# A graph network on one core: feature copy in 4-KB pieces, longer rings in the first convolution, overflow row kept on chip

## The edit

The copy is issued as two transfers whose pieces are 4 KB (eight rows), with an outer dimension of 32. In the first convolution three rings grow (node features 4 to 6, both results 3 to 6), ScalarE issues half of the window tables from tile 14 on, stores come one tile earlier in SyncE's order, and the index conversion of a part comes two tiles earlier. The overflow row of step 0 is loaded once in the window stage; each loop loads the row of the next step behind its store, and after the loop the first row again.

```diff
         @block.scalar
         def _(act):
-            half = NODES // 2
-            act.dma_start(C.big[0:B1, :], A.x[0:B1, :]).then_inc(C.copied, 16)
-            for n in range(2):
-                act.dma_start(C.big[B1 + n * half:B1 + (n + 1) * half, :], A.x[n * half:(n + 1) * half, :]).then_inc(C.copied, 16)
+            def pieces(dram):
+                return dram.rearrange("(a o q) f -> o a (q f)", o=32, q=8)
+
+            act.dma_start(pieces(C.big[B1:B2, :]), pieces(A.x[0:NODES, :])).then_inc(C.copied, 16)
+            act.dma_start(pieces(C.big[0:B1, :]), pieces(A.x[0:B1, :])).then_inc(C.copied, 16)
...
             sp.wait_ge(row_in, 32)
+            first = sp.value_load(C.ovmeta[0:1, 0:1], min_val=0, max_val=EDGES)
+            sp.dma_start(C.ov_row[:, :], C.emeta[ds(first, P), :]).then_inc(C.ov_restored, 16)
...
-def load_windows(nc, C, eng, t, arrived):
+def load_windows(nc, C, eng, t, arrived, first=0, last=NB):
     starts = nc.values_load_multi_w_load_instructions(
-        C.ptr[0:1, NB * t:NB * (t + 1)], engines=(eng.engine,), min_val=0, max_val=EROWS + P * (OV - 1))[1]
-    for b in range(NB):
-        eng.dma_start(C.wmeta[:, NB * t + b, :], C.emeta[ds(starts[b], P), :]).then_inc(arrived, 16)
+        C.ptr[0:1, NB * t + first:NB * t + last], engines=(eng.engine,), min_val=0, max_val=EROWS + P * (OV - 1))[1]
+    for b in range(first, last):
+        eng.dma_start(C.wmeta[:, NB * t + b, :], C.emeta[ds(starts[b - first], P), :]).then_inc(arrived, 16)
 
 def sage1_phase(nc, C, A):
-    WR, XR, OHR, HR, RR = 4, 4, 3, 3, 3
+    WR, XR, OHR, HR, RR = 4, 6, 3, 6, 6
...
-            for t in range(2, NT + 5):
+            for t in range(2, NT + 4):
                 if t + AHEAD < NT:
-                    load_windows(nc, C, sp, t + AHEAD, meta_in[part_of[t + AHEAD]])
+                    load_windows(nc, C, sp, t + AHEAD, meta_in[part_of[t + AHEAD]], 0, NB // 2)
                 if t < NT:
                     nodes(t)
-                if 4 <= t < NT + 4:
-                    store_features(t - 4)
-                if t >= 5:
-                    store_rows(t - 5)
+                if 3 <= t < NT + 3:
+                    store_features(t - 3)
+                if t >= 4:
+                    store_rows(t - 4)
...
                 relu(t)
+                if 2 <= t < NT - AHEAD:
+                    load_windows(nc, C, act, t + AHEAD, meta_in[part_of[t + AHEAD]], NB // 2, NB)
...
-                    if t == PARTS[n][0] - 6:
+                    if t == PARTS[n][0] - 8:
                         convert(n)
...
 class Overflow:
-        self.row = sb("ov_row", [P, 4], I32)
+        self.row, self.last = C.ov_row, kind == "pool"
...
     def sync(self, sp):
+        each = 16 if self.scale else 32
+        sp.wait_ge(C.ov_restored, 16 * (C.n_restored + 1))
+        sp.sem_inc(self.loaded, 16)
+        first = sp.value_load(C.ovmeta[0:1, 0:1], min_val=0, max_val=EDGES)
+        if not self.scale:
+            sp.dma_start(self.win[:, :], self.table[ds(first, P), :]).then_inc(self.loaded, 16)
         with sp.Fori(0, self.steps(sp)) as s:
-            start = sp.value_load(C.ovmeta[0:1, ds(s, 1)], min_val=0, max_val=EDGES)
+            start = sp.value_load(C.ovmeta[0:1, ds(s + 1, 1)], min_val=0, max_val=EDGES)
             row = sp.value_load(C.ovmeta[0:1, ds(s + OVS, 1)], min_val=0, max_val=P * (OV - 1))
+            sp.wait_ge(self.acc_made, s + 1)
+            sp.dma_start(self.table[ds(row + self.at, P), :], self.acc[:, :]).then_inc(self.stored, 16)
             sp.dma_start(self.row[:, :], C.emeta[ds(start, P), :]).then_inc(self.loaded, 16)
             if not self.scale:
                 sp.dma_start(self.win[:, :], self.table[ds(start, P), :]).then_inc(self.loaded, 16)
-            sp.wait_ge(self.acc_made, s + 1)
-            sp.dma_start(self.table[ds(row + self.at, P), :], self.acc[:, :]).then_inc(self.stored, 16)
             sp.wait_ge(self.stored, 16 * s + 16)
             sp.sem_inc(self.paced, 1)
+            sp.wait_ge(self.loaded, each * s + 2 * each)
+            sp.sem_inc(self.paced, 1)
         sp.sem_inc(self.done, 1)
+        if not self.last:
+            sp.dma_start(self.row[:, :], C.emeta[ds(first, P), :]).then_inc(C.ov_restored, 16)
+            C.n_restored += 1
```

More of the change, by code:

```diff
@@ L2645, in build @@
         C.iota = keep("iota", [P, TILE])
+        C.ov_row = keep("ov_row", [P, 4], I32)
         C.wbase = keep("wbase", [P, NW])
@@ L2702, in build @@
         C.gathered["scores"] = [ctx.enter_context(nc.semaphore(f"scores_gathered{k}")) for k in range(3)]
-        C.copied, C.n_copies = ctx.enter_context(nc.semaphore("copied")), 3
+        C.ov_restored, C.n_restored = ctx.enter_context(nc.semaphore("ov_restored")), 0
+        C.copied, C.n_copies = ctx.enter_context(nc.semaphore("copied")), 2
         for stage in stages:
```

## The program it belongs to

```python
edge_index = jnp.stack([src, dst])
x = _layernorm(x + L0(x))      # two SAGE convolutions
x = _layernorm(x + L1(x))      # attention over edges, then a feed-forward part
x = _layernorm(x + L2(x))      # three GCN convolutions
x = _layernorm(x + L3(x))      # mean of neighbours, one matrix

def sage_conv(x, src, dst, W_l, b_l, W_r, n_nodes):       # in L0
    agg = segment_sum(x[src], dst, num_segments=n_nodes)
    cnt = segment_sum(ones, dst, num_segments=n_nodes)
    mean = agg / jnp.maximum(cnt, 1.0)[:, None]
    return mean @ W_l.T + b_l + x @ W_r.T
# L0: sage_conv, relu, sage_conv
```

## The kernel as it stood

| | |
|---|---|
| median of three runs | 5357.65 us (5354.36 to 5358.85) |
| profiled execution | 5347.65 us, span 5345.8 us |
| busy: PE, DVE, POOL, ACT | 4165.2, 2981.4, 2977.4, 2061.3 us |
| end of the setup stage (first instruction behind its barrier) | 146.5 us |
| first gather of the first convolution | 219.09 us |

### One profiled run, no edit

One profiled execution on the slowest core, in us unless ns is written; L12 is line 12 of the kernel. 1 busy time (PEld: TensorE's weight loads), 2 busy tenths in 40 slices (PEclk: granted clock), 3 DMA queues, 4 the chain that ended last, 5 costly groups with the idle time before them and its releaser, 6 DMA issues. The chain is left out here.

```text
span 5345.8 us, 69318 instructions
## 1 busy us (share of the span) xinstructions
PE 4165.2 (78%) x18116; PEld 2786.9 (52%) x18116; DVE 2981.4 (56%) x10134; ACT 2061.3 (39%) x5016; POOL 2977.4 (56%) x3074
## 2 busy tenths in 40 slices
PE   1366667765999489989999979999788856665776
PEld 1244434443555266644444457777688843344655
DVE  2433337774222489975554533333577769995666
ACT  0022224443111133335555535555222247773444
POOL 0276657776777223322222265554577757776776
PEclk9899989998777699999999989999899977776676
DMA  9276666674111355544444445554699967774555
GB/s 303 55 194 190 188 197 207 209 212 132 55 55 55 125 156 173 170 143 145 143 145 145 133 133 165 160 164 152 218 309 308 309 176 209 211 202 126 156 159 149
DMA packets 1135965, 913.63 MB, mean 171 GB/s; under 512 B 146273, under 2 KB 1004796, under 8 KB 1134873
## 3 DMA queue, kind: packets, MB, share of 16 engines
q1 hardware_dynamic: 1036505, 664.58, 41.6%
q0 software_dynamic: 94288, 206.16, 13.4%
q10 hardware_dynamic: 4784, 38.46, 2.2%
HBM read 585.39 MB, written 361.84 MB: 177 GB/s over the span
## 5 line engine op out<-in xcount | busy, mean ns | idle before, releaser
L1245 POOL DMA_INDIRECT ga_win<-scratch_big,c_idx x392 | 373.1, 952 | 245.0 <-issue 96.4
L631 POOL DMA_INDIRECT sa_win<-scratch_big,c_idx x392 | 372.1, 949 | 164.3 <-issue 116.1
L1245 POOL DMA_INDIRECT gb_win<-scratch_big,c_idx x392 | 381.9, 974 | 125.3 <-issue 118.6
L1245 POOL DMA_INDIRECT gc_win<-scratch_big,c_idx x392 | 372.8, 951 | 124.3 <-issue 115.6
L1245 POOL DMA_INDIRECT sb_win<-scratch_big,c_idx x392 | 372.5, 950 | 124.5 <-issue 118.3
L1245 POOL DMA_INDIRECT po_win<-scratch_big,c_idx x392 | 372.2, 949 | 124.4 <-issue 112.5
L2597 POOL TENSOR_TENSOR ff_small<-ff_small,ff_half_pow 128x4 f32<-128x4 f32 x98 | 98.8, 1008 | 538.7 <-DVE ff_small L2565 538.7
L1422 POOL TENSOR_TENSOR at_sumT<-at_outT,at_xT 128x512 f32<-128x512 f32 x98 | 151.6, 1547 | 408.4 <-DVE at_hT L1554 305.8
L1680 PE MATMUL ga_prow<-c_wg,ga_h1T 128*128 128x256 f32 x1568 | 354.6, 379 | 1.8 <-ACT ga_outb L1721 1.8
L1680 PEld LDWEIGHTS ga_prow<-c_wg,ga_h1T 128*128 128x128 f32 x1568 | 297.8, 190 | 84.3 <-issue 48.8
L1721 ACT ACTIVATE ga_outb<-ga_prow,c_dinv 128x256 f32<-128x256 f32 x392 | 153.8, 475 | 271.8 <-PE ga_prow L1680 271.8
(11 more groups left out here) (562 smaller groups left out, 11179.4 us busy)
## 6 DMA issues: line engine op xcount, KB each, us to landing
scratch_big<-ga_outb SPq DMA_DIRECT2D x98, 512.0 KB, 3.4
gb_rin<-scratch_big SPq DMA_DIRECT2D x98, 512.0 KB, 5.4
at_win<-scratch_msga SPq DMA_DIRECT2D x392, 68.5 KB, 1.9
scratch_big<-in_x ACTq DMA_DIRECT2D x2, 12544.0 KB, 99.7
sa_xT<-in_xT SPq DMA_DIRECT2D x98, 256.0 KB, 3.1
scratch_sT<-sa_hT SPq DMA_DIRECT2D x98, 256.0 KB, 3.4
scratch_big<-sa_hrow SPq DMA_DIRECT2D x98, 256.0 KB
sb_hT<-scratch_sT SPq DMA_DIRECT2D x98, 256.0 KB, 3.7
```

The lines of the kernel that those rows point to most:

```text
L631: pool.indirect_dma_start(out=win[:, k, b, :], out_offset=None, in_=C.big[0:B2, :], in_offset=bass.IndirectOffsetOnAxis(ap=C.idx[:, 0, at: ...
L1245: pool.indirect_dma_start(out=win[:, k, b, :], out_offset=None, in_=table, in_offset=bass.IndirectOffsetOnAxis(ap=idx[:, at:at + 1], axis= ...
```

## Timing with the edit

The edit saved 1.6% of the run time.

The changed kernel takes 5269.41 us, median of four runs (5267.83 to 5275.29), against 5356.0 us for the kernel before (5347.13 to 5358.85): a ratio of 0.9843, 95% interval 0.9826 to 0.986, so about 86 us less by the medians and 84 us by the ratio. The profiled execution took 5275.29 us, span 5273.4 us.

What follows compares the result with a forecast made beforehand. The prediction took the copy to set the pace in the first 146 us and issue to idle the first convolution's gathers. Savings of 33 + 36 + 10 = 79 us off 5357.65 gave 5278 us, range 5240 to 5315.

Steps and rivals of the forecast that it cites:

- 33 us for the copy: Setup: with the copy in 4-KB pieces, small loads get through and setup ends some 33 us earlier.
- 36 for the first convolution: First convolution: longer rings, shared table loads and earlier conversions bring gather idle time to the second's; 36 of 40 us counted.
- 10 for the overflow row: Overflow steps: keeping the row on chip saves a wait and its issue in seven stages, less one load: about 10 us.
- Small loads between the pieces: Setup: SyncE's small weight loads wait between large copy packets; 4-KB pieces let them through, so copy and setup overlap.
- the old pieces at 32 KB: Copy before the change: some 1200 packets of about 32 KB, after taking 28 table loads of 128 rows off 4784.
- ScalarE's hold: Setup: about 9400 pieces overfill ScalarE's queue, holding it until roughly 1000 are left, at about 105 to 112 us.
- a window stage no longer than before: Window stage, behind setup: it takes no longer than before and hides the end of the copy.
- the wait of 1.14 us in the first convolution: Overflow step: keeping the row on chip saves this 1.14 us wait and its issue in each of seven stages.

## Review

### Why the prediction was right in its sum, and where its steps failed

The prediction of 5278 us (5240 to 5315) put three savings together, 33 us for the copy, 36 for the first convolution and 10 for the overflow row, 79 us in all. The kernel took 5269.41 us, some 86 us less than before. Taken one by one, from ratios to the kernel before, the parts are worth 34 us for the copy (alone: 0.9937), 13 us for the row (alone: 0.9976) and 41 us for the shared table loads (0.9919 without them, 0.9843 with them). They add up to 88 us, against 84 us for the whole by the same measure. The main causes of the faster kernel are thus two: SyncE issues only half of the window tables in the first convolution, and small loads no longer wait between large pieces of the copy. The sizes of the sum were right; several of its reasons were not.

**Small loads between the pieces.** The prediction said that weight loads waited for the copy's large packets and would get through between 4-KB pieces. This was right. 64-KB weight loads landed 23.7 us apart before and 1.8 us apart after, a factor of 13, with pieces of 51 and 4.1 KB, a factor of 12.5. With 49-KB pieces, and the order and outer dimension of the change kept, setup ended at 146.85 us as before, and the kernel lost all of the copy's gain (5301.75 us). The Trainium skill (DMA: Bandwidth & Descriptors, section Queues, rings and completion order) says that a DMA engine serves its queues in turn and changes between them after a whole packet; the trace agrees in that the spacing of the small loads fell with the size of the copy's pieces. The prediction had put the old pieces at 32 KB, because it counted 128 packets for each of 28 table loads; the profile's list of the first 146 us has 752 packets for the copy, 51 KB on average, so each table load counts 144 packets ((4784 - 752) / 28).

**ScalarE's hold and the window stage.** The prediction let ScalarE be held until some 1000 pieces were left, at 105 to 112 us, and setup end 33 us earlier for that reason, with a window stage no longer than before. Both halves failed, in opposite directions. ScalarE was held only until 79.5 us, with some 3,500 of about 9,400 pieces left (an estimate: 26 MB were moved in 80 us, some 2 MB of them other loads, of 38.4 MB). The last constants reached VectorE at 80.3 us, and setup ended at 100.7 us, 45.8 us earlier, behind VectorE's work on them and the loads after it. The window stage then ran while the copy was still going (it landed at 133 us) and took 70.2 us instead of 55.3 us, since its first loads waited behind the rest of it: VectorE's wait for them rose from 3.1 to 17.2 us. With these loads issued in setup the stage took 52.5 us and the kernel 5251.15 us, about 13 us less by the ratios. So 45.8 less 14.9 gives the 31 us by which the first gather of the profiled execution came earlier, close to the 33 us that had been reached by another way: luck of two errors. A late end of setup needs no hold on ScalarE: with the 49-KB pieces ScalarE was free at 2.1 us. But in all five kernels with 4-KB pieces the last constants reached VectorE 0.8 to 2.4 us after the hold ended, and setup ended at 96.0 to 100.7 us; whether the hold delays these constants was not taken apart.

**The first convolution.** The prediction gave the gain to longer rings, shared table loads and earlier conversions together. The size was right: the gathers' idle time fell from 164.3 to 125.3 us, that of the second convolution. But the rings have no part in it once the loads are shared: with all three back at their old lengths (4, 3 and 3) the kernel took 5266.84 us. With all tables loaded by SyncE again and the long rings, earlier stores and earlier conversions kept, it took 5309.4 us, and the idle time was 169.7 us. That kernel was 43 us faster than the one before by the ratio, no more than the copy and the row give (34 + 13), so without the sharing the other three changes gave nothing that shows. SyncE's round was 5.5 us a tile there, longer than the 5.0 us of four gathers, and SyncE waited for the other engines for only 4.5 us between 220 and 675 us; TensorE waited 137 us for node features that SyncE issues in the same round, 12 us in the changed kernel, and the gathers waited for their buffers. In the kernel before SyncE's round was 5.5 us too, but the gathers waited 40.6 us for indices from VectorE, which waited 284 us for row stores: the longer rings and earlier conversions took these waits away, and they came back at another place. With the loads shared and the short rings VectorE waited 1.8 us for row stores. What fills the 2.2 us of the round in which SyncE issues nothing was not taken apart, and whether the earlier stores and conversions matter once the loads are shared was not tried.

**The overflow row.** The prediction took the wait of 1.14 us in the first convolution as one that ended with the row's transfer, and so as saved in each of seven stages. This reading failed: with the row on chip VectorE's wait is still 1.14 us, now put down to issue, time in which the profile shows nothing that it waited for. In that stage the change saves nothing to speak of (GpSimd's wait for the indices 9.2 to 9.0 us with the row alone changed). The gain comes from the stages behind it, where the row used to be loaded after other issues of SyncE (in the second convolution at 766.98 us, 3.9 us behind the stage's first row): about 4 us each there, less up to 2 us at the loop's end. The sum, 13 us, was near the 10 us said by luck of two errors: nothing in the first stage, and more than 1.14 us in the others.

### What to carry to other kernels

A large copy in the background should be cut into small pieces where another queue loads small things that a stage waits for: here the copy's queue was busy for 113 us with 4-KB pieces and 115 us with large ones, and the spacing of the small loads fell with the size of the piece, from 23.7 to 1.8 us. What is behind a stage that ends earlier can run into the same copy, as the window stage did (70.2 us instead of 55.3), so loads that do not depend on the stage are best issued ahead. Before lengthening rings, add up what the issuing engine does in one round, with the gaps between its transfers, and compare it with the pace of the engine that should set the time: 5.5 against 5.0 us a tile here.

### What the runs showed of the hardware that was not expected

The first of ScalarE's two transfers of the copy, 25,088 KB in 4-KB pieces, was issued in about 0.75 us; the second held the engine for 77.98 us. With 49-KB pieces the second took 0.64 us. In the kernel before, SyncE issued nine loads of 128 rows in 0.4 to 0.65 us each and was held for 13.38 us at the tenth; ScalarE handed over one transfer of some 6,300 pieces at once and was held at the next.

A releaser in the profile is the event that came last, not always the one that matters: VectorE's wait of 1.14 us in front of the overflow row's indices stood behind the row's transfer before and behind "issue" after.
